# Two 64-token attention layers and their feeds written as one list of eight tile turns per engine, with the state stage's table of turns doubled on GpSimd

### Which function is being tuned?

```python
def _layer(x, wqkv, qs, ksc, wo, lg, lb, w1, b1, w2, b2):
    h = shift_token(x)                       # upper 64 features come from the token before
    q, k, v = jnp.split(h @ wqkv, 3, axis=-1)      # then (b, heads, n, 64)
    ...
    q, k = l2norm(q) * qs, l2norm(k) * ksc
    q, k = rotary_xpos(q, k)
    o = local_attention(q, k, v)             # own window of 64 and the one before
    x = x + o @ wo
    h = layernorm(shift_token(x)) * lg + lb
    a, g = jnp.split(h @ w1 + b1, 2, axis=-1)
    return x + (a * gelu(g)) @ w2 + b2

x = x + attn_a(layernorm(x))                 # delta rule
x = x + ffn(layernorm(x))                    # two _layer calls, one after the other
x = x + attn_b(layernorm(x))                 # complex diagonal state recurrence
x = x + ffn(layernorm(x))                    # the same two layers again
x = x + causal_attention(layernorm(x))
...
```

### Which lines change?

Each call of the two layers becomes one `Window` stage of eight tile turns: turns 0 to 3 are the four tiles in layer 0, turns 4 to 7 the same tiles in layer 1. The feeds ahead of, between and behind the two layers become steps of the same lists, tile by tile: `x_stats`, `x_root`, `x_norm`, `x_turn`, `refeed`. The copies into `feedT` move from VectorE (four operations of 256 columns for all tiles) to ScalarE (two of 128 for a tile). The gated unit's buffers and the layer's own transposed input get places of their own instead of those of `raw` and `feedT`. The table of turns moves to GpSimd, eight operations after each `k_parts` of the first call; as it has no fused operation there, each doubling takes six operations instead of four. The scaling of the later weights moves with it, the 128x2176 one of `gwa` included.

```diff
@@ the tensor list around the border between the layers (it was: "... down 2, down 3", then the next stage) @@
+ "... turn_p 3, shift 2, down 0, mix 3, turn_h 2, x_turn 4, gates 2, out 3, down 1, shift 3, down 2, x_turn 5, project 4, turn_h 3,
+  x_turn 6, gates 3, project 5, project_v 4, project 6, down 3, turn_over 4, x_turn 7, project_v 5, compare 4, turn_over 5, project 7, ..."
@@ the vector list there @@
+ "... h_norm 3, affine 3, square_sum 4, parts 4, glu 3, q_turn 4, norm 4, parts 5, h_add 3, square_sum 5, q_turn 5, keep_q 4, norm 5, ..."
@@ class Window, in_order @@
-                    next(beside, None)
+                    for _ in range(each_time if name == at else 0):
+                        next(beside, None)
@@ vector @@
+                def x_stats(u, b, done):
+                    j = u % TILES
+                    if u >= LAST_FEED:
+                        done("h_added", u - TILES)
+                        x_step(eng.tensor_tensor(x[:, j, :], x[:, j, :], hs[:, j, :], ALU.add))
+                        done("x_steps", x_steps[0] - 1)
+                    x_step(eng.bn_stats(stat(0, XSTATS + 6 * b, 6), x[:, j, :]))
+                    done("x_steps", x_steps[0] - 1)
+                    x_step(eng.bn_aggr(stat(0, XMEAN + 2 * j, 2), stat(0, XSTATS + 6 * b, 6)))
+                    done("x_steps", x_steps[0] - 1)
+                    x_step(eng.tensor_scalar(stat(0, XVAR + j), stat(0, XMEAN + 2 * j + 1), LN_EPS, None, ALU.add))
...
-                    "keep_low": keep_low, "add": add}, state_turns(eng) if (run, self.depth) == (0, 0) else iter(()))
-                if not self.last:
-                    self.waits(eng)("h_added", TILES - 1)
-                    eng.sem_inc(slot_free, TILES)
+                    "keep_low": keep_low, "add": add})
@@ scalar @@
+                def refeed(u, b, done):
+                    at = T * (u % TILES)
+                    done("x_turned", u)
+                    if u >= LAST_FEED:
+                        eng.activation(feedT[:, 0, at:at + T], x_bank(u), ACT.Copy).then_inc(slot_free, 1)
+                    else:
+                        n = min(T, N - at - 1)
+                        eng.activation(feedT[0:64, 0, at:at + T], x_bank(u)[0:64, :], ACT.Copy)
+                        eng.activation(feedT[64:128, 0, at + 1:at + 1 + n], x_bank(u)[64:128, 0:n], ACT.Copy).then_inc(signals["refed"], 1)
@@ pool @@
-                self.in_order(eng, base, WINDOW_ORDER["pool"], {"k_parts": k_parts, "ones": ones, "h_root": h_root})
+                self.in_order(eng, base, WINDOW_ORDER["pool"], {"x_root": x_root, "clear": clear, "k_parts": k_parts, "h_root": h_root}, state_turns(eng) if run == 0 else iter(()), "k_parts", 8)
@@ tensor @@
-                def project(j, b, done):
+                def project(u, b, done):
+                    done("refed", u)
+                    done("q_raw", u - 1)
+                    if u == TILES:
+                        done("glued", TILES - 2)
                     eng.matmul(bank(0, 0), tokens, w(0), start=True, stop=True).then_inc(signals["projected"], 1)
+                    done("k_raw", u - 1)
+                    if u == TILES:
+                        done("h_added", TILES - 2)
                     eng.matmul(bank(0, 1), tokens, w(1), start=True, stop=True).then_inc(signals["k_projected"], 1)
...
+                def x_turn(u, b, done):
+                    phase, j = divmod(u, TILES)
+                    if phase != 1:
+                        done("x_normed", feed_place(u))
+                    else:
+                        done("h_added", j)
+                    if phase:
+                        done("o_kept" if j < 2 else "added", TILES * phase - 2 + b)
+                    eng.transpose(x_bank(u), xn_of(b) if u >= LAST_FEED else hs[:, j, :], eye).then_inc(signals["x_turned"], 1)
@@ program @@
-        ffn0 = lambda n: [(Feed("window"), n), (Window(0, False), 2 * n), (Feed("again"), n), (Window(1, True), 2 * n + 1)]
         program = [
             (Feed("plain"), 0), (Delta(), 0),
-            *ffn0(0),
-            (Feed("plain"), 1), (State(), 0),
-            *ffn0(1),
-            (Feed("plain"), 2), (Causal(), 0),
+            (Window(), 0), (State(), 0),
+            (Window(), 1), (Causal(), 0),
@@ state_turns, one doubling @@
                 step(eng.tensor_scalar(turn_products[:, 0, 0:m_], lo(1), sL, None, ALU.mult))
                 step(eng.tensor_scalar(turn_products[:, 1, 0:m_], lo(1), cL, None, ALU.mult))
-                ready()
-                step(eng.scalar_tensor_tensor(out=turns[:, 0, L + 1:L + 1 + m_], in0=lo(0), scalar=cL, in1=turn_products[:, 0, 0:m_], op0=ALU.mult, op1=ALU.subtract))
-                step(eng.scalar_tensor_tensor(out=turns[:, 1, L + 1:L + 1 + m_], in0=lo(0), scalar=sL, in1=turn_products[:, 1, 0:m_], op0=ALU.mult, op1=ALU.add))
+                step(eng.tensor_scalar(turns[:, 0, L + 1:L + 1 + m_], lo(0), cL, None, ALU.mult))
+                step(eng.tensor_scalar(turns[:, 1, L + 1:L + 1 + m_], lo(0), sL, None, ALU.mult))
+                ready()
+                for w, op in ((0, ALU.subtract), (1, ALU.add)):
+                    step(eng.tensor_tensor(turns[:, w, L + 1:L + 1 + m_], turns[:, w, L + 1:L + 1 + m_], turn_products[:, w, 0:m_], op))
```

More of the change, by code:

```diff
@@ L601, in hybrid_layers @@
         WINDOW_ORDER = {
[L602 to L605, removed]
@@ L622, in hybrid_layers @@
         GPART = [(0, 128), (128, 128), (256, HID - 256)]
-        u_of = lambda b: wcv(0, "raw")[:, 384 * b:384 * b + 384]
-        g_of = lambda b: wcv(0, "raw")[:, 768 + 384 * b:768 + 384 * b + 384]
-        normed_of = lambda b: wcv(0, "raw")[:, 1536 + 128 * b:1536 + 128 * b + 128]
+        u_of = lambda b: two("u", b, 384)
+        g_of = lambda b: two("gelu", b, 384)
+        normed_of = lambda b: two("hn", b, 128)
+        fT_of = lambda b: two("fT", b, 128)
+        xn_of = lambda b: two("xn", b, 128)
@@ L636, in hybrid_layers, with x_steps_of, rope, last @@
+        def x_steps_of(u):
+            return FRONT_STEPS * (u + 1) if u < TILES else FRONT_STEPS * TILES + BACK_STEPS * (u + 1 - LAST_FEED)
         class Window(Stage):
             counts = window_counts
[L639 to L645, removed]
+            def rope(self, u, n, a, b):
+                return turnt[:, u // TILES, u % TILES, n, a:b].unsqueeze(1).broadcast_to([128, WIN_H, b - a])
+            def last(self, u):
+                return u // TILES * TILES + TILES - 1
+            def in_order(self, eng, base, order, steps_, beside=iter(()), at="", each_time=0):
@@ L711, in keep_low, with add @@
                     eng.tensor_copy(two("pT", b, 1024)[:, 0:512], bank(0, 4 + 2 * b)).then_inc(signals["p_first_kept"], 1)
-                def add(j, b, done):
-                    done("out", j)
+                def add(u, b, done):
+                    done("out", u)
+                    j = u % TILES
                     eng.tensor_tensor(hs[:, j, :], hs[:, j, :], bank(0, 5 + 2 * b)[:, 0:128], ALU.add).then_inc(signals["added"], 1)
[L717 to L723, removed]
-                    eng.tensor_scalar(stat(0, HVAR + j), stat(0, HMEAN + 2 * j + 1), LN_EPS, None, ALU.add).then_inc(signals["h_var"], 1)
@@ L726, in h_norm, with moments @@
[L726 to L731, removed]
+                def moments(u, b, done):
+                    done("shifted", u)
+                    j = u % TILES
+                    eng.bn_stats(stat(0, HSTATS + 12 * b, 6), hs[:, j, 0:64])
+                    eng.bn_stats(stat(0, HSTATS + 12 * b + 6, 6), values_bank(b)[:, 0:64]).then_inc(signals["h_stats"], 1)
+                    done("h_stats", u)
+                    eng.bn_aggr(stat(0, HMEAN + 2 * j, 2), stat(0, HSTATS + 12 * b, 12)).then_inc(signals["h_mean"], 1)
+                    done("h_mean", u)
+                    eng.tensor_scalar(stat(0, HVAR + j), stat(0, HMEAN + 2 * j + 1), LN_EPS, None, ALU.add).then_inc(signals["h_var"], 1)
@@ L732, in h_norm @@
+                def h_norm(u, b, done):
+                    done("h_root", u)
+                    done("h_turned", u - 2)
+                    j = u % TILES
                     for at, part in ((0, hs[:, j, 0:64]), (64, values_bank(b)[:, 0:64])):
@@ L734, in h_norm, with affine @@
                     ins.then_inc(signals["h_normed"], 1)
[L736 to L739, removed]
+                def affine(u, b, done):
+                    done("h_turned", u)
+                    done("gated", u - 2)
+                    l = u // TILES
+                    eng.tensor_scalar(fT_of(b), values_bank(b)[:, 128:256], lgb[:, l, 0:1], lgb[:, l, 1:2], ALU.mult, ALU.add)\
@@ L749, in glu, with h_add @@
                     ins.then_inc(signals["glued"], 1)
-                def h_add(j, b, done):
-                    done("down", j)
+                def h_add(u, b, done):
+                    done("down", u)
+                    j = u % TILES
```

(86 more changed lines are left out.)

374 lines of the change are left out of this document (187 added, 187 removed), and 13 rows, old and new, of the table WINDOW_ORDER.

### What did one profiled run look like?

The page is one execution under the profiler, slowest core; times in us unless marked ns, Lnnn a source line. Parts: engine busy times, 40 slices in busy tenths (PEclk is TensorE's granted clock), DMA queues, the critical chain, the costliest instruction groups (busy, mean ns, idle before and its releaser), DMA issues. The chain is left out here.

```text
span 724.8 us, 19882 instructions; the slowest of 8 cores (717.6 to 724.8 us)
## 1 busy us (share of the span) xinstructions
PE 484.3 (67%) x8188; PEld 356.9 (49%) x8188; DVE 529.8 (73%) x1506; ACT 317.4 (44%) x872; POOL 185.2 (26%) x259
## 2 busy tenths in 40 slices
PE   3798557776777466787667758994545658985144
PEld 1595225652567132466246634663234558984014
DVE  4987699858975439975798665785875684496886
ACT  2533346625754005752575336774142554322114
POOL 4902432016400117301540010001100525252110
PEclk9999788996899658899789976998666775555566
DMA  6018000000000000000000000000000000000000
GB/s 185 2 26 266 13 1 1 1 1 0 1 2 1 0 0 1 0 2 1 0 2 2 1 0 1 2 2 1 1 0 1 0 2 2 0 0 0 0 0 14
DMA packets 4686, 9.80 MB, mean 14 GB/s; under 512 B 786, under 2 KB 2580, under 8 KB 4500
## 3 DMA queue, kind: packets, MB, share of 16 engines
q1 hardware_dynamic: 4628, 9.04, 4.3%
HBM read 8.78 MB, written 0.26 MB: 12 GB/s over the span
## 5 line engine op out<-in xcount | busy, mean ns | idle before, releaser
L1880 PE MATMUL P<-turnt,wqkv 32*32 32x17 f32 x3840 | 58.1, 209 | 4.5 <-issue 4.5
L1880 PEld LDWEIGHTS P<-turnt,wqkv 32*32 32x32 f32 x3840 | 57.1, 149 | 4.8 <-issue 4.8
L237 POOL TENSOR_TENSOR small<-small,minus_half 128x4 f32<-128x4 f32 x11 | 11.2, 1014 | 152.3 <-DVE small L1001 144.1
L803 ACT ACTIVATE arena<-P,small 128x128 f32<-128x128 f32 x128 | 44.9, 380 | 5.4 <-DVE small L699 5.2
L1863 PE MATMUL P<-feedT,gwa 128*128 128x128 f32 x136 | 25.7, 376 | 16.5 <-DVE arena L1718 15.9
L1105 PE MATMUL P<-masks,arena 128*128 128x128 f32 x40 | 10.1, 402 | 39.4 <-DVE arena L1007 19.3
L854 POOL TENSOR_TENSOR small<-small,minus_half 128x1 f32<-128x1 f32 x16 | 9.0, 562 | 106.9 <-DVE small L724 106.9
L1316 ACT ACTIVATE arena<-P,small 128x128 f32<-128x128 f32 (+3 forms) x64 | 30.1, 524 | 13.4 <-DVE small L1243 13.1
L668 DVE TENSOR_REDUCE small<-arena 128x16 f32<-128x1024 f32 x16 | 19.4, 1211 | 22.3 <-ACT arena L776 22.3
L1734 DVE STREAM_TRANSPOSE wqkv<-arena 128x512 f32<-128x512 f32 x30 | 20.7, 701 | 19.8 <-PE P L1880 17.3
L769 ACT ACTIVATE arena<-P 128x512 f32<-128x512 f32 x16 | 9.4, 586 | 56.2 <-PE P L862 56.2
(11 more groups left out here) (342 smaller groups left out, 1520.2 us busy)
## 6 DMA issues: line engine op xcount, KB each, us to landing
wqkv<-in_L_ffn_wqkv SPq DMA_DIRECT2D x1, 1536.0 KB, 6.7
gwa<-in_gates_a SPq DMA_DIRECT2D x1, 1088.0 KB, 13.3
turnt<-in_rope SPq DMA_DIRECT2D x2, 512.0 KB, 9.9
w<-in_L_ffn_w SPq DMA_DIRECT2D x1, 682.0 KB, 9.1
fw<-in_routed_w SPq DMA_DIRECT2D x2, 320.0 KB
bf_tables<-in_bf_tables SPq DMA_DIRECT2D x1, 544.0 KB, 8.1
wwo<-in_window_wo SPq DMA_DIRECT2D x1, 512.0 KB, 7.5
masks<-in_masks SPq DMA_DIRECT2D x1, 384.0 KB, 4.1
```

What stands on the lines that cost most here:

```text
L803: ins = eng.activation(two("p", b, 1024)[:, KEYS * h:KEYS * h + KEYS], bank(0, 4 + 2 * b + h // 4)[:, KEYS * (h % 4):KEYS * (h % 4) + KEYS ...
L1880: ins = eng.matmul(bank_[rows, b], ring_gates[rows, k, TILE_BLOCKS * a + b], ring_factor[rows, k, TILE_BLOCKS * a + b], start=False, stop= ...
```

### How fast was the old version?

| | before |
|---|---|
| time, median of 3 | 727.86 us (726.78 to 728.68) |
| profiled execution, its own time | 726.87 us |
| span of the slowest core | 724.8 us (cores 717.6 to 724.8) |
| TensorE (PE) busy | 484.3 us, 67% |
| VectorE (DVE) busy | 529.8 us, 73% |
| ScalarE (ACT) busy | 317.4 us, 44% |
| GpSimd (POOL) busy | 185.2 us, 26% |
| mean granted TensorE clock | 0.783 of full speed |

### What did the forecast say?

VectorE was taken as nearest its limit inside a layer, and no engine at the borders, where tail, feed and head run serially. 727.9 - 27 (borders and feeds, two calls) - 4.3 + 1 (table) = 697.6 us; predicted 697.5, range 686 to 709.

### Faster or slower?

The edit saved 4.9% of the run time.

The changed kernel takes 692.31 us (median of 4, 691.62 to 692.40) beside 728.27 us for the kernel before on the same chip: a ratio of 0.9505, 95% interval 0.9485 to 0.9525, so about 36 us less. Two executions behind this document, one of 737.91 us (kernel before) and one of 705.52 us (table on VectorE), ran with a lower granted clock on one half of the cores and are left out.

The account below looks back on a forecast made before the run.

Parts of the forecast that it names:

- main cause: Border between the two layers: layer 1's first projections start under layer 0's tail, gaining 8 us a call.
- The size of the border: Between layer 0 and layer 1: first projections start near 338, five microseconds earlier; whole gain 8 us a call.
- idle VectorE and the clock: At the border, layer 1's first projections share the tail's warm clock and idle VectorE; part of the 8 us.
- The feed ahead of the layers: Feed before layer 0, same form as the one behind plus shifted copies: 3 us gained a call.
- the one behind them: Feed behind the layers, 5.1 us long: tile by tile about half stays exposed, 2.5 us gained a call.
- The table of turns: First layer of the first call: moving the table off VectorE saves 4.3 us, with 1 us taken back for GpSimd.
- the first term: Table on VectorE: the first call's first layer is 4.3 us longer than the second call's, and this goes.
- The second term: GpSimd does some 60 small operations and the wide scaling between its rotations of k: 1 us taken back.
- The rival of a blocked VectorE: About 60 more GpSimd operations each hold VectorE half a microsecond or more, k rotations come late: 732 us; chance slower 0.04.
- the move of the table: Table of turns from VectorE to GpSimd in the first call: 4.3 us gained, 1 us taken back, 3.3 net.

### Why was the prediction right, and where it was off?

**The direction and the main cause held.** The change merges the two layers of each call into one list, and the prediction said that most of the gain would come from layer 1 starting under the tail of layer 0. The kernel went from 728.27 to 692.31 us; with each list cut in two again at the border, and all else kept, it took 710.78 us on a chip where the kernel before took 726.30. The open border, with the order of steps that was written for it, is thus worth about 21 of the 36 us, some 10 us a call: from the first projection of layer 0 to the first rotation of k in layer 1 the second call takes 80.7 us before, 70.7 us after, and 80.8 us with the border closed (medians over the cores). With the border closed the feed between the layers stays quick (0.7 us instead of 3.1 us), but the fourth tile of layer 0 ends 2.2 us later than before, because its steps were set back for an open border. So by an estimate some 4 of the 21 us may be this order's and not the overlap's; no run separates them.

**The size of the border was put too low: 8 us forecast, 10.0 measured.** The prediction counted the five microseconds between the third tile's last add (338.16) and the next stage's start (343.40), and three for idle VectorE and the clock. By the medians of the second call the ten are made up otherwise. The distance from the start of the third tile's last add to the first projection of layer 1 fell from 5.2 to 0.2 us, so 5.0 us as forecast. That add itself comes 3.5 us earlier in its layer (67.9 instead of 71.4 us after the layer's first projection), which the prediction had no term for; with the border closed it comes at 68.8 us, so most of it comes with the rewritten order within the layer and without any overlap. The fourth tile pays: its last add moves from 73.5 to 82.7 us, while layer 1 already runs. From layer 1's first projection to its first rotation of k it takes 2.6 instead of 4.2 us, 1.6 us less, and here the clock shows. The windows view over the first two projections of layer 1 in the second call, in the kernel before (start and end, length, then busy us and instruction count of TensorE, its weight loads, VectorE, ScalarE and GpSimd; the third figure from the end is the granted clock, 0.50 being 1.2 GHz and 1.00 2.4 GHz):

```profile
343.40:345.10 1.70, 1.70 (x3) 0.84 (x4) 0.00 (x0) 0.00 (x0) 0.77 (x2) 0.62 0.00 0
344.89:346.81 1.92, 1.92 (x4) 0.89 (x3) 0.00 (x0) 0.60 (x1) 0.00 (x0) 0.50 0.00 0
```

and in the changed kernel:

```profile
312.66:313.70 1.04, 1.04 (x4) 0.56 (x4) 0.68 (x3) 0.55 (x2) 0.22 (x1) 1.00 0.00 0
313.53:314.60 1.07, 1.07 (x5) 0.47 (x3) 0.00 (x0) 0.61 (x2) 0.00 (x0) 1.00 0.00 0
```

Before, TensorE had been busy only 0.63 of the 2.23 us ahead of the first one, and the clock fell to its lower level while they ran, 1.70 us and 1.92 us long; now matmuls of layer 0 run right up to them, the clock stays full, and they take 1.03 us and 1.02 us. From the start of the first to the end of the second it was 3.4 us and is 1.9 us. With the border closed the first one takes 1.70 us again, at a granted clock of 0.62, although the feed ahead of it is down to 0.7 us. Over the wider stretch from the fourth tile's root in layer 0 to the rotation of layer 1's second tile, 18.4 us became 8.2 us.

**The feeds held.** The feed ahead of the layers was put at 3 us gained and gave 3.2 us a call (6.2 to 3.0 us from the first statistics to the first projection); the one behind them was put at 2.5 and gave 2.5 us (5.7 to 3.3 us from the last add to the next stage's matmul). Four tiles went through each step together before; now only one tile's chain is exposed.

**The table of turns is where a term was mis-sized.** The prediction took 4.3 us for it on VectorE and 1 us for what GpSimd would give back, 3.3 us net. The size of the first term holds: the kernel before without the table and the scalings takes 4.3 us less. That all of it lies in the first layer doesn't: by the medians the first layer loses 3.9 us and the second 1.4. The second term was sized too low. In the changed kernel the first call is 4.7 us shorter without them (148.7 to 144.0 us), so the stretches show nearly the whole cost still there; the time puts it at 1.5 to 2.3 us, within wide intervals. Beside the same kernel with the table on VectorE (693.20 us), the changed one (690.99 us) gains 2.2 us by its place, not 3.3. The cost is split over both layers: 2.2 us in layer 0 and 2.7 us in layer 1, and the two have different causes. The windows view of the changed kernel gives layer 0 from its first rotation of k, first call and second, then layer 1 up to its last add, first call and second (TensorE, its weight loads, VectorE, ScalarE, GpSimd, clock):

```profile
81.51:150.19 68.68, 49.82 (x463) 34.35 (x461) 55.54 (x108) 41.27 (x128) 33.84 (x52) 0.92 0.01 1
249.00:315.27 66.27, 49.43 (x463) 34.45 (x461) 53.12 (x108) 41.08 (x128) 19.39 (x21) 0.92 0.00 1
150.19:219.40 69.21, 52.44 (x491) 38.05 (x491) 57.23 (x130) 41.53 (x128) 48.78 (x52) 0.90 0.00 1
315.27:382.16 66.89, 52.49 (x491) 38.27 (x491) 57.00 (x129) 41.51 (x128) 21.42 (x22) 0.90 0.01 1
```

In layer 0 the same 108 operations keep VectorE busy 2.4 us longer while GpSimd builds the table, and that is as much as the stretch is longer (68.7 and 66.3 us); without the table VectorE's busy time there is 53.3 us (median over the cores, 55.5 with it). In layer 1 VectorE is busy only 0.2 us longer and the stretch is 2.3 us longer: there it waits. One such wait can be read in GpSimd's timeline of the first call:

```profile
182.31 1.24 POOL L907 TENSOR_TENSOR arena<-arena,turnt 128x256 f32<-128x256 f32 x1
...
189.93 5.79 POOL L2162 TENSOR_SCALAR gwa<-gwa,gates_columns 128x2176 f32<-128x2176 f32 x1
195.70 0.61 POOL L2164 TENSOR_SCALAR gwv<-gwv,gates_columns 128x128 f32<-128x128 f32 x1
196.39 0.53 POOL L2167 TENSOR_SCALAR state_weights<-state_weights 64x128 f32<-64x128 f32 x1
197.00 1.08 POOL L928 TENSOR_TENSOR small<-small,minus_half 128x1 f32<-128x1 f32 x2
```

and in VectorE's, around the same moment:

```profile
195.01 0.15 DVE L754 TENSOR_SCALAR small<-small 128x1 f32<-128x1 f32 x1
...
197.60 0.32 DVE L761 TENSOR_SCALAR arena<-hs,small 128x64 f32<-128x64 f32 x1 [1.42 <-POOL small L928]
```

and for the same operation in the second call:

```profile
360.89 0.32 DVE L761 TENSOR_SCALAR arena<-hs,small 128x64 f32<-128x64 f32 x1 [0.19 <-POOL small L928]
```

The fourth rotation of layer 1 starts 32.1 us after the first one (182.31 and 150.19); in the second call, without the table, 24.2 us after it (339.45 and 315.27). The root of a 128x1 column that VectorE needs can be taken at 195.16 and runs at 197.00, behind the last 0.56 us of the 5.79 us scaling and the two short operations after it, and VectorE stands for 1.42 us, where it stands for 0.19 us in the second call. That is 1.2 us of the 2.3; the rest is not assigned to a wait. GpSimd has time to spare in the sum (33% busy), but its operations run in the order of its list, and the six from 187.25 to 196.92 stand ahead of small ones that VectorE needs. No run moved them to another place, so this step is read from the trace and not tested.

**The rival of a blocked VectorE came true in small, and was rightly priced low.** The prediction's strongest way to a slower kernel, at 732 us, was that sixty more GpSimd operations each hold up VectorE by half a microsecond or more. (By its own terms, sixty times half a microsecond on top of 697.6 us gives about 728 us; the rest had no row behind it.) In the changed kernel without the table VectorE is busy 504.6 us in all, with it 507.3 us: the hold-ups by the table come to about 2.7 us of VectorE's time, not 30, and nearly all of it lies in layer 0. A single hold-up is seen best where GpSimd rotates k, which both kernels have:

```profile
322.32 1.26 POOL L909 TENSOR_TENSOR arena<-arena,turnt 128x512 f32<-128x512 f32 x1
322.42 1.19 DVE L710 SCALAR_TENSOR_TENSOR small<-small 128x16 f32<-128x16 f32 x1
323.65 0.17 DVE L712 SCALAR_TENSOR_TENSOR small<-small 128x16 f32<-128x16 f32 x1
```

An operation of 16 columns lasts 1.19 us and ends with GpSimd's of 512 columns (both near 323.6); its neighbour of the same size takes 0.17 us. The Trainium skill, "SBUF — State Buffer", section "SBUF: two separate sides", says that VectorE and GpSimd share a pair of ports under an exclusive lock, held for a whole instruction, and that a VectorE operation with two SBUF inputs is one that can be kept waiting; the trace agrees, with 1.19 us beside 0.17 us. That a short operation of GpSimd can hold VectorE only for its own length would explain why sixty small ones cost so little; no run here isolates it.

**The sum.** Forecast 727.9 - 27 - 3.3 = 697.6 us; measured 692.31 us, so 36.0 us instead of 30.3. By the medians: the border gave 20.0 us in two calls (twice the second call's) where 16 were forecast, the feeds ahead and behind 11.3 us where 11 were, the move of the table 1.2 us where 3.3 were (the first call gained 18.2 us, the second 17.0). Layer 1 gave twice 1.6 us that had no term in the forecast. It doesn't come from the open border, as with the border closed layer 1 of the second call is still shorter (65.6 us; 66.5 in the changed kernel, 68.2 before); which of the other edits brings it no run isolates. That the error is only 5.3 us is in part luck, since the table missed the other way from the border and layer 1.

### What carries over to other kernels?

Where stages of several tiles are separated by a barrier, look at when the first tile of the next stage could start: here a tile-wise dependency in place of the barrier, with lists of steps rewritten for it, gave 10 us a border, twice the visible gap. The other half came from a third tile that was brought forward at the cost of the fourth (3.5 us) and from a head of the next layer in which TensorE keeps its full granted clock (1.6 us). The quicker feed with the lists cut apart again gave nothing in that stretch (80.8 us beside 80.7), partly because their order was made for an open border. Work moved to an idle engine is not hidden because the engine is idle. Here it kept VectorE busy 2.4 us longer in one layer and stood ahead of a short operation that VectorE waited for in the other (1.42 us); it would be worth trying to place such a group of operations where nothing short stands behind it, which no run here did.

### What did the runs show of the hardware?

- VectorE can be held up without its work changing: the same 108 operations of layer 0 kept it busy 55.5 us beside a GpSimd that was busy 33.8 us, and 53.1 us beside one busy 19.4 us.
- The same scaling of 128x2176 f32 values by a column takes 5.79 us on GpSimd and 1.35 us on VectorE (in the kernel before), a factor of 4.3. The Trainium skill, "GPSIMD Engine Reference", section "4.1 Engine selection", calls one-input elementwise work on GpSimd roughly line-rate; this measurement differs from that and decides here.
- Cores that run the same program differ by several us in one stretch, and the granted clock goes with it. With the table on VectorE, layer 0 of the first call took 76.3 to 76.9 us on five cores of one execution (mean granted clock 0.86 to 0.87) and 79.6 us on the other three (0.83); in an execution on another chip it took 81.7 us on two cores (0.80), with VectorE busy 63.5 us there and 63.4 us on the core of 76.3 us. Terms of one or two microseconds read from a single core are uncertain by that; hence the medians over eight cores.
